# Four program blocks merged into one, head outputs loaded two tiles further ahead, and a held-back score chunk at each change of strip

**Profiler page.** How to read it: one execution, slowest core, us unless ns; L and a number is a source line. 1 busy time by engine, 2 the same in 40 slices (tenths; PEclk the granted TensorE clock), 3 DMA queues, 4 the chain that set the end, 5 groups by cost and what they waited for, 6 DMA issues and landing times. The chain is left out here.

```text
span 2006.6 us, 35447 instructions
## 1 busy us (share of the span) xinstructions
PE 1873.4 (93%) x10049; PEld 1559.5 (78%) x10050; DVE 1465.4 (73%) x2779; ACT 1147.0 (57%) x2415; POOL 688.8 (34%) x537
## 2 busy tenths in 40 slices
PE   6999999879999999999899999999997999978999
PEld 4688888658888778888788888788886988866777
DVE  7777776358878778788678787788775666656775
ACT  3255553247666666766566666666765776751221
POOL 1167611072210521212421105212104676638763
PEclk9999999989999999999999999999998999988999
DMA  6233332241221111311212211211215898957742
GB/s 243 86 126 120 116 120 74 80 114 38 75 66 47 54 44 49 83 51 39 59 38 74 64 47 50 53 48 33 85 43 188 300 304 293 313 203 260 264 157 94
DMA packets 139147, 230.53 MB, mean 115 GB/s; under 512 B 29937, under 2 KB 71025, under 8 KB 132472
## 3 DMA queue, kind: packets, MB, share of 16 engines
q1 hardware_dynamic: 63584, 141.41, 21.0%
q10 hardware_dynamic: 60568, 62.11, 10.2%
q0 software_dynamic: 14848, 25.26, 4.4%
HBM read 173.97 MB, written 67.31 MB: 120 GB/s over the span
## 5 line engine op out<-in xcount | busy, mean ns | idle before, releaser
L889 ACT ACTIVATE pt_hi<-p_tr 128x512 fp32r<-128x512 f32 (+3 forms) x640 | 342.4, 535 | 279.1 <-PE p_tr L1039 264.5
L971 DVE TENSOR_TENSOR pt_lo<-p_tr,pt_hi 128x512 fp32r<-128x512 f32 (+3 forms) x640 | 390.2, 610 | 122.0 <-ACT pt_hi L889 115.3
L875 ACT ACTIVATE prob<-p_s,row_min 128x512 f32<-128x512 f32 (+3 forms) x640 | 397.5, 621 | 85.7 <-DVE row_min L964 39.1
L1039 PE MATMUL p_tr<-cst,prob 128*128 128x128 f32 x2176 | 344.2, 273 | 7.2 <-issue 6.8
L1039 PEld LDWEIGHTS p_tr<-cst,prob 128*128 128x128 f32 x2176 | 271.0, 141 | 65.8 <-issue 7.9
L73 PE MATMUL p_o<-pt_hi,v_hi 128*128 128x512 f32 (+3 forms) x640 | 285.3, 446 | 35.8 <-DVE head_out L989 34.1
L803 POOL TENSOR_TENSOR q_hi<-pair_raw,cst 128x512 fp32r<-128x512 f32 x64 | 82.5, 1290 | 665.5 <-PE p_s L1018 591.4
L947 DVE TENSOR_REDUCE chunk_min<-p_s 128x1 f32<-128x512 f32 (+1 forms) x384 | 251.6, 656 | 36.3 <-PE p_s L1018 30.0
L1016 PE MATMUL p_s<-k_hi,q_hi 128*128 128x512 f32 (+3 forms) x640 | 240.6, 376 | 23.0 <-POOL k_lo L806 13.9
L75 PE MATMUL p_o<-pt_hi,v_lo 128*128 128x512 f32 (+3 forms) x640 | 235.3, 368 | 0.0
L1018 PE MATMUL p_s<-k_hi,q_lo 128*128 128x512 f32 (+3 forms) x640 | 234.4, 366 | 0.0
(11 more groups left out here) (205 smaller groups left out, 3828.6 us busy)
## 6 DMA issues: line engine op xcount, KB each, us to landing
pair_raw<-in_wgu SPq DMA_DIRECT2D x32, 1024.0 KB, 7.8
qk_heads<-t SPq DMA_DIRECT2D x80, 256.0 KB, 2.4
pair_raw<-qk_heads SPq DMA_DIRECT2D x80, 256.0 KB, 3.3
inv_cols<-inverse_sums ACTq DMA_DIRECT2D x64, 256.0 KB, 3.2
o_heads<-head_out ACTq DMA_DIRECT2D x64, 256.0 KB, 2.3
pair_raw<-o_heads SPq DMA_DIRECT2D x16, 1024.0 KB, 5.8
dn_raw<-in_wdn ACTq DMA_DIRECT2D x30, 512.0 KB, 6.1
expert_rows<-rows_out ACTq DMA_DIRECT2D x32, 384.0 KB, 4.0
```

Source lines behind the costliest of these rows:

```text
L875: nc.scalar.activation(prob[:, at:at + w], p_s[:, m % SRING, 0:w], ACT.Exp, bias=row_min[:, row % NRING:row % NRING + 1], scale=-1.0, accu ...
L889: nc.scalar.activation(pt_hi[:, m % PRING, x:TG], p_t[:, m % TRING, x:TG], ACT.Copy)\
L971: v.tensor_tensor(pt_lo[:, m % PRING, x:TG], p_t[:, m % TRING, x:TG], pt_hi[:, m % PRING, x:TG].bitcast(F32), ALU.subtract).then_inc(pt_re ...
L1039: last = nc.tensor.transpose(p_t[:, m % TRING, i * P:(i + 1) * P], prob[:, at:at + P], ident)
```

**Timings so far.**

| what | value |
|---|---|
| time, median of 3 runs | 2006.75 us (2001.51 to 2007.65) |
| profiled execution, its own time | 2008.39 us |
| its span | 2006.6 us |
| PE (TensorE matmul) busy | 1873.4 us, 93% |
| DVE (VectorE) busy | 1465.4 us, 73% |
| ACT (ScalarE) busy | 1147.0 us, 57% |
| POOL (GpSimd) busy | 688.8 us, 34% |
| DMA share, 1500 to 1806 us | 0.79 |
| attention: first to last score product starts | 410.3 to 1485.0 us |

**Task.**

```
xn = layernorm(x)                                   # x: 1 x 2048 x 512
q, k, v = xn@Wq+bq, xn@Wk+bk, xn@Wv+bv              # 16 query heads, 4 key/value heads, 128 wide
q, k = rope(q), rope(k)
wei = softmax(tril(q @ k.T * 16**-0.5))             # causal, 2048 x 2048 for each head
s = (wei @ v) @ Wo + bo
scores = sqrt(softplus(xn @ gate_w.T))              # 32 experts, the best 6 for each token
routed = sum over the 6 of weight * expert(xn)      # at most 192 tokens per expert, silu(g)*u, then down
shared = clip(silu(xn @ sg.T) * (xn @ su.T)) @ sd.T
out = x + s * silu(routed + shared)
```

**Modification.** All stages stand in one block. Each engine goes from its last instruction of a stage to its first of the next, and semaphores guard single tiles where a barrier stood. For that the stages use common memory (`bands`, `left`, `right`, one PSUM tensor of 8 banks). Expert 0's token rows are transposed and split near the end of attention; the gate and up weights of experts 0 and 1 are split by GpSimd after the last score chunk. `combine` has four PSUM banks, and head outputs are loaded four tiles ahead of the store where they were loaded two ahead. In attention, no score chunk is made after a strip's first unit, and two are made after its second; the product that ends the strip before comes between them. In `project`, 12 small VectorE operations of the routing weights move from the shared expert to the stretch before `pos_ready`, and ScalarE in place of SyncE issues the stores of the shared rows. The diff is cut, and changes of indentation alone are left out.

```diff
@@ project
-            for t in range(NT):
-                sp.wait_ge(down_evicted, t + 1)
-                sp.dma_start(d["shared"][t * P:(t + 1) * P, :], row_out[:, t % 4, :]).then_inc(row_stored[t % 4], 16)
-            for k in range(4):
-                sp.wait_ge(row_stored[k], 16 * 8)
...
+                    act.wait_ge(down_evicted, t + 1)
+                    act.dma_start(d["shared"][t * P:(t + 1) * P, :], row_out[:, t % 4, :]).then_inc(row_stored[t % 4], 16)
...
+            for k in range(K):
+                link(v.tensor_tensor(rc, hot(k), score, ALU.mult))
+                link(v.tensor_reduce(wk[:, k, :], rc, AX.X, ALU.add))
+
             dve.wait_ge(pos_ready, 1)
...
-                if g < K // 2:
-                    for k in (2 * g, 2 * g + 1):
-                        link(v.tensor_tensor(rc, hot(k), score, ALU.mult))
-                        link(v.tensor_reduce(wk[:, k, :], rc, AX.X, ALU.add))
@@ attend
+    OPENING = 8
...
                 yield "unit", g, r, k
+            if not more and u == JU - OPENING:
+                yield ("experts",)
                 want = u + 1 + AHEAD - HOLD + sum(u >= a for a in EXTRA)
                 want = min(want, JU) if u + 1 + AHEAD - HOLD < JU else u + 1 + AHEAD - HOLD
+            if k == 0 and (g, r) != groups[0]:
+
+                want = made
                 for c in chunks[made:want] if more or made < JU else []:
                     yield "chunk", *c
...
+        sp.wait_ge(early["wv_ready"], 2)
+        for k in range(4):
+            sp.wait_ge(early["row_stored"][k], 16 * 4)
             with sp.Fori(0, KV) as j:
                 for r in range(NG):
                     load(j, 0, r)
...
+        pool.wait_ge(early["turned"], 4 * ROPED)
+        pool.wait_ge(early["shared_ready"], NC + 1)
             with pool.Fori(0, KV) as j:
...
+        pool.wait_ge(scores_ready, JU * KV + SCORE_CREDIT)
+        for e in range(2):
+            whole = lambda m: m.rearrange("p c (u v) -> p (c u) v", v=P)
+            pool.wait_ge(mlp["gu_loaded"][e], 16)
+            nc.gpsimd.tensor_tensor(whole(mlp["gu_hi"][e]), whole(mlp["gu_raw"][:, e, :, :]),
+                                    ones.unsqueeze(1).to_broadcast([P, NC * 2 * I // P, P]), ALU.mult).then_inc(split_hi, 1)
+            pool.wait_ge(split_hi, 24 * KV + e + 1)
+            nc.gpsimd.tensor_tensor(mlp["gu_lo"][e], mlp["gu_raw"][:, e, :, :], mlp["gu_hi"][e].bitcast(F32),
+                                    ALU.subtract).then_inc(mlp["first_gu"], 1)
...
+            def first_tokens():
+
+                pe.wait_ge(exp_done, JU * KV + SRING)
+                mlp["turn_tokens"](pe, 0, 0)
...
             head(0, True, begin=True)
+
+        pe.wait_ge(early["down_evicted"], NT)
             for_each_head(pe, head)
@@ experts
-            step(E - 1, 1, False, False)
+        lows(E - 1, 1)
+        gate(E - 1, 1)
+        mix["round_heads"](act, 0, 0)
+        evict(E - 2, 0)
+        store(E - 2, 0)
+        mix["round_heads"](act, 1, 1)
             evict(E - 1, 1)
             store(E - 1, 1)
...
-            tokens(0, 0)
+        pe.wait_ge(mlp["first_gu"], 1)
             gate_up(0, 0)
-            tokens(1, 1)
+        mlp["turn_tokens"](pe, 1, 1)
+        pe.wait_ge(*attention["out_ready"])
+        pe.wait_ge(mlp["first_gu"], 2)
@@ combine
+    BANKS = 4
+    p_s = keep["psum"][:, 2:2 + BANKS, :]
...
+        def step(t, b, heads_ahead):
+            if heads_ahead:
+                load_heads(t + 4, b)
+            load_shared(t + 2, b)
+            store(t, b)
+            load_x(t + 2, b)
+        for b in range(2):
+            load_heads(2 + b, b)
...
+        for b in range(2):
+            pool.wait_ge(mlp["stored"][b], 16 * (E // 2) + 16)
             with pool.Fori(0, NT // 2) as i:
...
+        def step(t, q, ahead):
+            if ahead:
+                rest_of_heads(t + 2, q % 2)
+            blend(t, q % 2)
+            if ahead:
+                next_slots(t + 2, q % 2)
+            finish(t, q % 2, q)
...
+        rest_of_heads(0, 0)
+        dve.wait_ge(mlp["dn_ready"], E + CR)
             for b in range(2):
                 v.memset(chosen[:, b, :, :], 0.0).then_inc(cleared, 1)
...
+        rest_of_heads(1, 1)
+        with dve.Fori(0, NT // BANKS - 1) as i:
+            for q in range(BANKS):
+                step(BANKS * i + q, q, True)
@@ build
-        project(nc, ins, d, keep)
-        nc.disable_value_cache = True
...
+                 "psum": ctx.enter_context(nc.psum_tensor("banks", [P, 8, 512], F32)),
+                 "semaphore": lambda n: ctx.enter_context(nc.semaphore(n))}
+        block = ctx.enter_context(nc.Block())
+        early = project(nc, ins, d, keep, block)
+        nc.disable_value_cache = True
```

More of the change, by code:

```diff
@@ L43 @@
 ROPED = HEADS + KV
+UNITS = [4 * (r + 1) for r in range(NG)]
+BEFORE = [sum(UNITS[:r]) for r in range(NG)]
+HU = sum(UNITS)
+PRING, NRING = 4, 8
 C_ID, C_MASK, C_UPPER, C_ONES, C_ITEM, C_BASE = 0, 128, 256, 384, 512, 544
@@ L153, in project @@
         down_psum, down_evicted = sem("down_psum"), sem("down_evicted")
-        block = ctx.enter_context(nc.Block())
         PAIRS = ROPED // 2
@@ L649, in _, with attention_parts, attend @@
                     last.then_inc(down_psum, 1)
[L652 to L663, removed]
+    return {"turned": rot_ready, "row_stored": row_stored, "scattered": scattered, "xn_stored": xn_stored, "wv_ready": wv_ready,
+            "shared_ready": shared_ready, "down_psum": down_psum, "down_evicted": down_evicted}
+def attention_parts(nc, keep):
+    with ExitStack() as ctx:
+        sb = lambda n, s, dt=F32: ctx.enter_context(nc.sbuf_tensor(n, s, dt))
+        m = {"prob": sb("prob", [P, HU * TG])}
+        m |= {n: sb(n, [P, PRING, TG], F32R) for n in ("pt_hi", "pt_lo")}
+        m |= {n: sb(n, [P, 2, TG]) for n in ("inv_cols", "head_out")}
+        m |= {"mask": sb("mask", [P, TG]), "chunk_min": sb("chunk_min", [P, NRING, 4]), "row_min": sb("row_min", [P, NRING]),
+              "chunk_sum": sb("chunk_sum", [P, NG, 4, NG])}
+        m |= {n: sb(n, [P, NG, 4]) for n in ("row_sum", "inv_sum")}
+    return m
+def attend(nc, ins, d, keep, block, early, parts, mlp):
     JU = G * HU
-    SRING, TRING, PRING, NRING = 5, 2, 4, 8
+    SRING, TRING = 5, 2
     LAG = 2
@@ new lines, in attend, with rows @@
+    sum_chain, inv_ready, inv_stored = sem("sum_chain"), sem("inv_ready"), sem("inv_stored")
+    cols_loaded = [sem(f"cols_loaded{b}") for b in range(2)]
+    pv_done, out_ready = sem("pv_done"), sem("out_ready")
+    index_loaded = sem("index_loaded")
+    out_stored = [sem(f"out_stored{b}") for b in range(2)]
+    SCORE_CREDIT, PV_CREDIT = HU, 16
+    groups = [(g, r) for g in range(G) for r in range(NG)]
+    def rows(g, r):
+        return [(i, 16 * g + 4 * r + i, r + 1) for i in range(4)]
@@ new lines, in attend, with turns @@
+    chunks = [(g, r, i, c) for g in range(G + 1) for r in range(NG) for i in range(4) for c in range(r + 1)]
+    opening = [("chunk", *c) for c in chunks[:AHEAD - HOLD]]
+    def turns(more):
+        made = AHEAD - HOLD
+        for u, (g, r, k) in enumerate((g, r, k) for g, r in groups for k in range(UNITS[r])):
+            if k == LAG - 1 and (g, r) != groups[0]:
+                yield "out", *groups[NG * g + r - 1], 0
+            yield "unit", g, r, k
+            if not more and u == JU - OPENING:
+                yield ("experts",)
+            want = u + 1 + AHEAD - HOLD + sum(u >= a for a in EXTRA)
+            want = min(want, JU) if u + 1 + AHEAD - HOLD < JU else u + 1 + AHEAD - HOLD
+            if k == 0 and (g, r) != groups[0]:
+                want = made
+            for c in chunks[made:want] if more or made < JU else []:
+                yield "chunk", *c
+            made = max(made, want)
+        yield "out", *groups[-1], 0
@@ new lines, in _, with split, nth, queries @@
+    @block.gpsimd
+    def _(pool):
+        def split(hi, lo, raw, done, count):
+            blocks = lambda m: m.rearrange("p (a b) -> p a b", b=P) if len(m.shape) == 2 else m
+            nc.gpsimd.tensor_tensor(blocks(hi), blocks(raw), ones.unsqueeze(1).to_broadcast([P, TG // P, P]),
+                                    ALU.mult).then_inc(split_hi, 1)
+            pool.wait_ge(split_hi, count)
+            nc.gpsimd.tensor_tensor(lo, raw, hi.bitcast(F32), ALU.subtract).then_inc(done, 1)
+        for s in (q_split, k_split, v_split):
+            pool.sem_inc(s, 4)
+        pool.sem_inc(scores_ready, SCORE_CREDIT)
+        pool.sem_inc(pv_done, PV_CREDIT)
+        pool.sem_inc(exp_done, SRING)
+        pool.sem_inc(pt_ready, TRING)
+        pool.sem_inc(out_ready, 2)
+        pool.sem_inc(inv_stored, 16 * NG)
+        for b in range(2):
+            pool.sem_inc(out_stored[b], 16)
+        for name in ("x_psum", "gu_ready", "gu_done", "y_done", "in_ready", "dn_ready"):
+            pool.sem_inc(mlp[name], 2)
+        for b in range(2):
+            pool.sem_inc(mlp["stored"][b], 16)
```

(180 more changed lines are left out.)

1191 lines of the change are left out of this document (485 added, 706 removed).

**After the run.** Run time went down by 2.7%.

The changed kernel takes 1952.26 us (median of 4 runs, 1948.2 to 1953.53) against 2005.42 us: the ratio is 0.9733, 95% interval 0.9711 to 0.9756, or 53 us less. The profiled execution of the changed kernel took 1948.2 us, the quickest of its four, and the profiled one of before was slower than its median; so the spans of the two traces, 2006.6 and 1946.4 us, differ by 60.2 us, 7 more than the medians.

What follows compares the result with a forecast made beforehand. TensorE was taken to bound the kernel, busy 93% of the span, with pauses where blocks meet. Gains of 15 + 13 + 24 + 17 - 2 = 67 us gave 1940 us, range 1918 to 1964.

Steps and rivals of the forecast that it cites:

- The entry into attention: Border into attention: PE's 13.9 us wait for the first split keys nearly all goes, opening chunks gain about 2; together 15 us.
- The entry into the experts: Between attention's last product and the first expert product: some 9 us go with weights and tokens ready beforehand.
- a fuller start: Start of the experts: clock and early loads give perhaps 4 us more.
- The entry into the combination: Last expert product to third output tile: 25 of 48.5 us go, less 1 us for expert 30's eviction.
- The 1 us taken off for the eviction of expert 30: Into the combination: 1 us lost because that eviction now stands behind a rounding of head outputs.
- The change of strip: Attention: one more chunk could hide nearly all of PE's 34.1 us wait, but exponentials may lag; counted 17 us.
- The strongest way to slower: Doubled chunks stall PE 1.5 us at 63 strip changes, early GpSimd splits slow VectorE: 2015 us; slower by over 0.3%: 0.03.
- The routing operations: The 12 moved routing operations delay the rotation by about 2 us.

**Why the prediction was right, and where it was wrong.**

The kernel became 53 us quicker, from 2005.42 to 1952.26 us, and the forecast was 1940 us with a range of 1918 to 1964. The main cause is as forecast: TensorE no longer stands still at the three borders between stages, because the operands of the next stage are loaded, split or rounded while the stage before still multiplies. By the traces the three borders with their starts gave 18.0 us (attention), 15.8 us (experts) and 18.8 us (combination), 52.6 us of the 60.2 us by which the two spans differ. With the loads of attention alone delayed until the shared expert was out of PSUM, a pause of 12.5 us came back and the kernel took 1973.1 us. For the other two borders the cause is shown by a run in part, or read from the traces, as said below.

One by one, in the order of the prediction:

- *The entry into attention, 15 us.* Right, 18.0 measured: the pause of 13.9 us is gone, and the opening before the first transposes shrank from 16.2 to 12.1 us where 2 us less had been forecast. Before, the granted clock of the opening was 0.72 (410 to 427 us); now it is 1.00.
- *The entry into the experts, 9 us and 4 more for a fuller start.* Right: 9.7 us from the last transposes to the first expert product, and 6.1 us from there to the last eviction (272.5 against 266.4 us). The second number is loose, as six more kernels with the merged border took 263.1 to 269.8 us for that stretch. Over the first 40 us of it the granted clock was 0.85 before, and is 1.00 now. This border was not tested alone on the chip, so its cause is read from the two traces and not shown by a run.
- *The entry into the combination, 24 us.* The mechanism is right, the size is 5 us too high. The pause of 13.9 us and the slow first tiles (34.6 us for two tiles whose normal time is 23.1) are gone, worth 25.4 us as forecast. Two things gave back 6.6 of it, and neither was in the sum: the output tiles run at 11.81 us instead of 11.53 (4.2 us over 15 tiles), and the stretch from the last tile's start to the end is 2.4 us longer, since VectorE now adds up a tile's rows after the low part of the tile two further on, where it used to be a tile ahead: the last gather is issued 5.7 us after the last tile's first product, and was 16.1 us ahead of it. The 1 us taken off for the eviction of expert 30 is as forecast: the wait of the last expert's products for it went from 1.2 to 2.1 us, inside the experts' stretch. With the rounding of the first heads put after the last store, a pause of 5.9 us and 2 us of slow first tile came back, for 1957.1 us in all. With nothing but a meeting of the five engines there, it was 1953.3 us. So the preparation of the heads is shown for 8 of the 25.4 us, and a bare meeting costs 1 to 3. The rest, the longer part of the first pause and the whole second one, is read from the traces, and what the end of a real block cost was not measured apart.
- *The change of strip, 17 us.* This is the step that failed: 2.4 us by the traces. The prediction said that one more score chunk between the strip's last product and the next strip's first would hide nearly all of the 34.1 us that PE waited for the divided strip, less something for the exponentials. The first half is true, the wait fell to 2.6 us. But the wait for the exponentials, for which the sum left half of it, took back all: the wait for the score banks rose from 7.2 to 38.2 us, and attention ran 1080.1 us against 1082.5. With the strip rule alone taken back the kernel took 1953.05 us against 1952.26, so the rule was worth nothing that the runs resolve. The prediction had named the danger (five banks, two chunks in a row) but had not followed ScalarE's order: holding the chunk back also held back the exponential in that place, and so the bank that the pair's second chunk needs came free a whole unit later. With one exponential moved into that place, and nothing else, the kernel took 1927.5 us, 25 us less, of which 20 in attention; the two waits together fell from 40.8 to 24.1 us. That shows both that the wait was real time and what had taken it. The strongest way to slower had this stall at 1.5 us for each of 63 changes of strip; it came to 0.55 us in 70 pauses. The 2015 us forecast for that case leaves nothing for its other half, a slower VectorE: 94.5 us of stalls in place of the 34.1, with the other terms kept, already make some 2017 us.
- *The routing operations, 2 us slower.* Too high: 0.2 us, within what two executions differ by. They filled 6.4 us in which VectorE had waited for the positions, and the first q and k product starts at 101.1 us against 100.9. The projection then ran quicker, 218.0 us against 223.4, which accounts for the 5.2 us gained ahead of attention besides the pause and was in no term of the sum. Its cause is open: with all operands of these products moved onto other multiples of 64 bytes it took 217.4 us.

The sum of 67 us was thus 15 too high at the strips and 5 too high at the combination, 3 too low at each of the first two borders and 7 too low in the projection: 60 us by the traces, 53 by the medians. The range held because three terms that could be read as pauses came out within 5 us each; the one that depended on an order between two engines was not right. Part of it is luck: terms 20 us too high met terms 13 us too low, and 5 of these 13 are the quicker projection, for which the sum had no term.

The slow stretches after pauses were part of the sum. The granted clock in the 15 us of the first output tile, before (first line) and now (second line; span of the stretch, busy us of each engine, granted clock, DMA share, GB/s):

```profile
1806.00:1821.00 15.00, 14.26 (x49) 10.96 (x49) 4.10 (x7) 0.00 (x0) 11.93 (x13) 0.79 0.77 245
...
1750.00:1765.00 15.00, 15.00 (x61) 11.22 (x60) 6.13 (x8) 2.93 (x2) 7.52 (x9) 0.98 0.67 235
```

The Trainium skill, page "TensorE: Matmul & The Clock Gate", section "Part 1: The HAM clock gate", states that an idle array is given 1.2 GHz and a busy one 2.4 GHz. The traces agree on the two levels: before, the granted clock was 0.50 from 1796 to 1812 us, in the later part of the pause and in the first products after it, and 1.00 from 1814 to 1816 us; 0.79 and 0.98 are means over parts at either level.

**What to carry to other kernels.**

Look for the gain of a merged program in what can be made ready across the border, and price it by the pause of the limiting engine plus the slow stretch after it; a meeting of engines with nothing behind it cost 1.8 us of TensorE's time. When an instruction is delayed to fill another engine's wait, follow every engine that walks the same order: what is tied to that instruction moves with it, and if it frees a buffer of a short ring, the wait comes back under another name. Compare the sum of an engine's waits, not the one that was aimed at: here 41.3 us became 40.8.

**What the runs showed of the hardware.**

- Products of the same shape have slightly different paces with the tiles in other places: 223.4 against 218.0 us for the q and k projection, 11.53 against 11.81 us for an output tile, both with at most 0.5 us of waits of PE and with a granted clock of 1.00. Moving the operands of both onto multiples of 64 bytes brought the output tile to 11.65 us and left the projection at 217.4; the cause is settled only in part.
- The granted clock falls also around short pauses. In the kernel with the meeting PE waited 2.1 us up to 1747.6 for the last eviction but one, and 1.8 us from 1750.5, and the windows (span of the stretch, busy us of each engine, granted clock, DMA share, GB/s) read:

```profile
1740.00:1750.00 10.00, 7.92 (x43) 6.08 (x42) 4.79 (x6) 6.88 (x6) 2.41 (x1) 1.00 0.36 127
1750.00:1756.00 6.00, 4.22 (x13) 2.86 (x12) 2.71 (x3) 1.02 (x1) 0.00 (x0) 0.78 0.59 176
1756.00:1766.00 10.00, 10.00 (x42) 7.67 (x40) 4.91 (x4) 0.19 (x1) 5.98 (x5) 0.96 0.46 183
```

The first output tile took 13.4 us there. The changed kernel has the first of these pauses alone, up to 1746.6, and its slow stretch a little earlier, in the last expert's products (0.86 from 1740 to 1750, and 0.50 from 1748 to 1750); its first output tile took 11.8 us. So in the changed kernel the clock fell after a pause of 2.1 us; in the kernel with the meeting it was still 1.00 after that pause and fell, to 0.50 from 1754 to 1756, only after the second one.
